# A post-norm decoder layer on eight cores: scales and row factors with fewer small VectorE steps, three more TensorE fillers, and a new order of the work

## What was changed

Five things change. (1) `WARM` asks for eight fillers behind chunk 0 instead of five. (2) `total` adds the four quarters by four matmuls of one column that accumulate into one PSUM column, instead of one matmul of four columns. (3) `scale` loses the reduction over four columns and the second reciprocal: it clips the mean, inverts it, and makes `mean_part`, the mean over 128, from PSUM. (4) `x_factors` and `y_scale` use `mean_part` with the row maximum itself, in place of multiply, reciprocal and multiply. (5) The list of steps from chunk 2 on is rearranged, with other banks and other turns of DVE and ACT; two waits are added that the new order needs (ACT's first sum of a matrix other than gate waits for all of q, k and v; the first `od` of both slots waits for v).

```diff
-WARM = (10, 5, 5)
+WARM = (10, 8, 5)
@@ layer_steps: the last steps; all lines from chunk 2 on differ in this manner
-    do(at(M1, "down", 0, 1, parts=4)[0:2], at(S1, "down", 0, 0, parts=4)[0:3], at(M1, "down", 0, 1, parts=4)[2:3])
-    do(at(O1, "yT", 1, 0), at(S1, "down", 0, 0, parts=4)[3:4], ("y_round", 1, 2), ("y_cast", 1, 2), ("y_round", 1, 3))
-    do(("y_cast", 1, 3), at(M1, "down", 0, 1, parts=4)[3:4], ("out", 0, 0), ("out", 0, 1), ("out", 1, 0))
-    do(at(S0, "yT", 1, 1), at(W1, "down", 1, 1, parts=4)[0:1], ("out_norm", 0), at(O1, "yT", 1, 2), at(M0, "yT", 1, 3))
-    do(("out", 1, 1), at(O0, "down", 1, 0, parts=4), ("out_norm", 1), at(W1, "down", 1, 1, parts=4)[1:4])
...
+    do(at(S0, "down", 0, 0, parts=4)[1:2], at(W1, "down", 0, 1, parts=4)[1:3], at(W0, "yT", 0, 3), ("y_cast", 1, 1))
+    do(at(M0, "yT", 1, 0), ("y_cast", 1, 2), ("y_cast", 1, 3), at(S0, "down", 0, 0, parts=4)[2:4], at(W0, "yT", 1, 1))
+    do(at(W1, "down", 0, 1, parts=4)[3:4], at(O0, "yT", 1, 2), at(M0, "yT", 1, 3), ("out", 0, 0), ("out", 0, 1))
+    do(at(M1, "down", 1, 0, parts=4)[0:2], ("out", 1, 0), ("out_norm", 0), ("out", 1, 1))
+    do(at(M1, "down", 1, 0, parts=4)[2:4], ("out_norm", 1), at(S1, "down", 1, 1, parts=4))
@@ scalar, abs
+                    if (k, q) == next(p for p in act_sums.names if p[0] > 0):
+                        for g in range(NG):
+                            wait_full(act, ("k", g))
...
@@ vector, scale
-                    dve.tensor_reduce(m, ps[at][:, 0:4], AX_X, ALU.add).then_inc(emptied[at], 1)
+                    link(dve.tensor_scalar(m, ps[at][:, 0:1], 1.0 / (FF * D), Q_EPS, ALU.mult, ALU.max))
+                    dve.reciprocal(w_scale[:, k:k + 1], m).then_inc(scale_ready, 1)
+                    dve.tensor_scalar(mean_part[:, k:k + 1], ps[at][:, 0:1], 1.0 / (FF * D * QB), Q_EPS / QB,
+                                      ALU.mult, ALU.max).then_inc(emptied[at], 1)
...
-                    link(dve.tensor_scalar(m, m, 1.0 / (FF * D), Q_EPS, ALU.mult, ALU.max))
-                    dve.reciprocal(w_scale[:, k:k + 1], m).then_inc(scale_ready, 1)
-                    dve.wait_ge(scale_ready, k + 1)
-                    link(dve.reciprocal(w_inv[:, k:k + 1], w_scale[:, k:k + 1]))
@@ vector, x_factors
-                    link(dve.tensor_scalar(c(1), c(1), QB, None, ALU.mult))
-                    link(dve.reciprocal(c(2), c(1)))
-                    link(dve.tensor_scalar(c(3), c(2), w_inv[:, 0:1], None, ALU.mult))
-                    dve.tensor_scalar(factor_diag[:, s, :], ident[:], c(3), None, ALU.mult).then_inc(factor_ready, 1)
-                    link(dve.tensor_scalar(c(4), c(2), w_inv[:, 1:2], FWHT_SCALE, ALU.mult, ALU.mult))
+                    dve.tensor_scalar(factor_diag[:, s, :], ident[:], c(0), mean_part[:, 0:1], ALU.mult, ALU.mult).then_inc(factor_ready, 1)
+                    link(dve.tensor_scalar(c(4), c(0), mean_part[:, 1:2], FWHT_SCALE, ALU.mult, ALU.mult))
@@ vector, y_scale
-                    link(dve.tensor_scalar(c(6), c(6), QB, None, ALU.mult))
-                    link(dve.reciprocal(c(8), c(6)))
-                    link(dve.tensor_scalar(c(8), c(8), w_inv[:, 2:3], None, ALU.mult))
+                    link(dve.tensor_scalar(c(8), c(5), mean_part[:, 2:3], None, ALU.mult))
@@ tensor, od and total
-                    if g == 0 and s == 0:
+                    if g == 0:
...
-                    ins = pe.matmul(out[:, 0:4], ones[:], abs_sum[:, k, :], start=True, stop=True)
+                    for q in range(4):
+                        ins = pe.matmul(out[:, 0:1], ones[:], abs_sum[:, k, q:q + 1], start=q == 0, stop=q == 3)
```

More of the change, by code:

```diff
@@ L126 @@
 CHOICE = ("abs", "t_round", "e_norm", "pt", "v", "aT", "x1T", "x2qT", "h1", "t2", "yT", "factor", "k_out", "q_out", "xproj")
-DVE_TURNS = {('aT', 0), ('aT', 1), ('aT', 3), ('abs', 0, 0), ('abs', 0, 1), ('e_norm', 0), ('e_norm', 1), ('e_norm', 2), ('e_norm', 3), ('factor', 1), ('h1', 0, 3), ('k_out', 1), ('k_out', 2), ('pt', 0, 0, 0), ('pt', 0, 1, 0), ('pt', 0, 1, 1), ('pt', 0, 1, 2), ('pt', 1, 1, 1), ('pt', 1, 1, 2), ('pt', 1, 1, 3), ('pt', 2, 0, 1), ('pt', 2, 1, 1), ('pt', 2, 1, 3), ('pt', 3, 0, 0), ('q_out', 2), ('q_out', 3), ('t2', 1, 2), ('t_round', 0, 0), ('t_round', 0, 1), ('t_round', 0, 3), ('t_round', 2, 0), ('t_round', 2, 2), ('v', 2), ('v', 3), ('x2qT', 0), ('xproj', 0), ('yT', 1, 0)}
+DVE_TURNS = {('aT', 0), ('aT', 1), ('aT', 3), ('abs', 0, 1), ('e_norm', 0), ('e_norm', 1), ('e_norm', 2), ('e_norm', 3), ('factor', 0), ('factor', 1), ('h1', 0, 1), ('k_out', 1), ('k_out', 3), ('pt', 0, 0, 0), ('pt', 0, 0, 1), ('pt', 0, 1, 0), ('pt', 0, 1, 1), ('pt', 0, 1, 3), ('pt', 1, 0, 1), ('pt', 1, 1, 1), ('pt', 1, 1, 2), ('pt', 2, 0, 0), ('pt', 2, 0, 1), ('pt', 2, 1, 0), ('pt', 2, 1, 1), ('pt', 2, 1, 2), ('q_out', 1), ('q_out', 2), ('q_out', 3), ('t_round', 0, 0), ('t_round', 0, 1), ('t_round', 0, 3), ('t_round', 2, 0), ('t_round', 2, 2), ('t_round', 2, 3), ('v', 0), ('v', 1), ('v', 2), ('v', 3), ('x2qT', 0), ('xproj', 0), ('yT', 0, 0), ('yT', 0, 3), ('yT', 1, 0)}
 def layer_steps():
@@ L169, in layer_steps @@
     do(at(S1, "v", 3, parts=4)[1:2], at(O0, "k", 0, parts=4)[1:2], at(O1, "q", 0, parts=4)[1:2], ("warm", 2))
-    do(at(M1, "v", 1, parts=4)[2:3], at(M0, "v", 0, parts=4)[2:3], ("wv_split", 2), ("x_split", 2), ("w_split", 2))
-    do(at(O0, "k", 0, parts=4)[2:3], ("wv_split", 3), at(S1, "v", 3, parts=4)[2:3], ("x_split", 3), ("w_split", 3))
-    do(at(M0, "v", 0, parts=4)[3:4], at(M1, "v", 1, parts=4)[3:4], at(S1, "v", 3, parts=4)[3:4], ("masks",))
+    do(("x_split", 2), at(M1, "v", 1, parts=4)[2:3], ("wv_split", 2), ("w_split", 2), ("x_split", 3), ("wv_split", 3))
@@ L173, in layer_steps @@
+    do(at(M0, "v", 0, parts=4)[2:3], ("w_split", 3), at(S1, "v", 3, parts=4)[2:3], at(M0, "v", 0, parts=4)[3:4])
+    do(at(S1, "v", 3, parts=4)[3:4], at(O0, "k", 0, parts=4)[2:3], ("masks",), at(M1, "v", 1, parts=4)[3:4])
     do(at(O1, "q", 0, parts=4)[2:4], ("q_out", 0), at(O0, "k", 0, parts=4)[3:4], ("k_out", 0), at(S1, "q", 1))
-    do(("q_out", 1), at(M1, "ms", 0, 1, 3), at(M0, "ms", 0, 1, 2), at(W1, "ms", 0, 1, 1), at(W0, "ms", 0, 1, 0))
-    do(at(S1, "k", 1), at(O1, "xproj", 1), ("k_out", 1), at(S1, "pt", 0, 1, 3), ("abs", 0, 0), at(W1, "ms", 0, 0, 1))
@@ L176, in layer_steps @@
[L176 to L220, removed]
@@ L221, in layer_steps @@
-    do(at(S0, "h2", 1, 2), at(O1, "yT", 0, 0), at(S1, "yT", 0, 1), ("y_max", 1, 0), ("y_max", 1, 1), ("y_cast", 0, 2))
-    do(at(W0, "h2", 1, 3), ("y_cast", 0, 3), ("y_max", 1, 2), ("y_max", 1, 3), at(O1, "yT", 0, 2), ("y_scale", 1))
-    do(at(O0, "yT", 0, 3), ("y_round", 1, 0), ("y_round", 1, 1), ("y_cast", 1, 0), ("y_cast", 1, 1))
-    do(at(M1, "down", 0, 1, parts=4)[0:2], at(S1, "down", 0, 0, parts=4)[0:3], at(M1, "down", 0, 1, parts=4)[2:3])
-    do(at(O1, "yT", 1, 0), at(S1, "down", 0, 0, parts=4)[3:4], ("y_round", 1, 2), ("y_cast", 1, 2), ("y_round", 1, 3))
@@ L226, in layer_steps @@
-    do(("y_cast", 1, 3), at(M1, "down", 0, 1, parts=4)[3:4], ("out", 0, 0), ("out", 0, 1), ("out", 1, 0))
-    do(at(S0, "yT", 1, 1), at(W1, "down", 1, 1, parts=4)[0:1], ("out_norm", 0), at(O1, "yT", 1, 2), at(M0, "yT", 1, 3))
-    do(("out", 1, 1), at(O0, "down", 1, 0, parts=4), ("out_norm", 1), at(W1, "down", 1, 1, parts=4)[1:4])
+    do(("q_out", 1), at(W1, "ms", 0, 1, 1), at(W0, "ms", 0, 1, 0), at(M0, "ms", 0, 1, 2), at(M1, "ms", 0, 1, 3))
+    do(at(O1, "k", 1), ("k_out", 1), ("sums_inv", 0, 1), at(S1, "xproj", 1), at(O1, "pt", 0, 1, 1))
@@ new lines, in layer_steps @@
+    do(at(O0, "pt", 0, 1, 0), ("abs", 0, 0), at(M1, "ms", 0, 0, 3), at(W1, "ms", 0, 0, 1), at(W0, "ms", 0, 0, 0))
+    do(("abs", 0, 1), at(M0, "ms", 0, 0, 2), at(S1, "xproj", 0), at(O1, "k", 3), ("k_out", 3), at(W0, "pt", 0, 0, 1))
+    do(("abs", 0, 2), at(M0, "pt", 0, 1, 2), at(M1, "pt", 0, 0, 0), at(O0, "pt", 0, 1, 3), ("abs", 0, 3))
+    do(("sums_inv", 0, 0), at(O1, "energy", 0), at(M1, "ms", 1, 0, 3), at(M0, "ms", 1, 0, 2), at(W1, "ms", 1, 0, 1))
+    do(at(W0, "ms", 1, 0, 0), at(S1, "energy", 1), at(O0, "energy", 2), at(S0, "v", 2, parts=4)[2:3])
@@ new lines, in layer_steps @@
+    do(at(M1, "total", 0), ("scale", 0), at(O1, "energy", 3), ("t_round", 0, 0), at(S0, "v", 2, parts=4)[3:4])
+    do(at(W1, "ms", 1, 1, 1), at(W0, "ms", 1, 1, 0), at(M0, "ms", 1, 1, 2), at(M1, "ms", 1, 1, 3), ("t_round", 0, 1))
+    do(("e_inv", 0), ("e_norm", 0), at(S1, "k", 2), ("t_clip", 0, 0), at(W1, "od", 0, 0), ("o", 0, 0))
+    do(at(W0, "od", 0, 1), ("k_out", 2), ("sums_inv", 1, 0), at(M0, "q", 2), ("t_round", 0, 2), ("o", 0, 1))
+    do(("q_out", 2), ("e_inv", 3), ("e_norm", 3), at(S0, "pt", 1, 1, 0), at(S1, "pt", 1, 0, 1), ("sums_inv", 1, 1))
@@ new lines, in layer_steps @@
+    do(at(O0, "pt", 1, 0, 0), at(W1, "ms", 2, 0, 1), at(W0, "ms", 2, 0, 0), at(M0, "ms", 2, 0, 2))
+    do(at(M1, "ms", 2, 0, 3), at(S1, "pt", 1, 1, 1), at(S0, "q", 3), at(O0, "od", 1, 0), ("t_clip", 0, 1))
```

(55 more changed lines are left out.)

## The computation

```python
# x: (4, 512, 512) f32, ctx: (4, 512, 256)
x = layernorm(x + causal_attention(x, w_qkv, w_o))          # 16 heads of 32
x = layernorm(x + x @ softmax((ctx Wq + bq)(ctx Wk + bk)^T)^T)  # x_m = einsum('bln,bmn->blm')
def act_quant(x):     # per row, 8 bits
    scale = 128 / clip(max|x|, 1e-5);  return clip(round(x * scale), -128, 127) / scale
def weight_quant(w):  # ternary
    scale = 1 / clip(mean|w|, 1e-5);   return clip(round(w * scale), -1, 1) / scale
gate, up = act_quant(x) @ weight_quant(w_gate).T, act_quant(x) @ weight_quant(w_up).T
h = act_quant(hadamard(silu(gate) * up))                     # 2048 wide
x = layernorm(x + h @ weight_quant(w_down).T)
```

## Baseline

| | us |
|---|---|
| median of 3 runs (146.03 to 146.59) | 146.57 |
| the profiled execution's own time | 146.0 |
| its span, slowest core (4) | 144.2 |
| spans of the eight cores | 141.7 to 144.2 |
| busy PE, core 4 | 133.8 (93%) |
| busy DVE | 107.0 (74%) |
| busy ACT | 101.4 (70%) |

### Profiler output for the unedited kernel

One profiled execution on the slowest core, in us unless ns is written; L12 is line 12 of the kernel. 1 busy time (PEld: TensorE's weight loads), 2 busy tenths in 40 slices (PEclk: granted clock), 3 DMA queues, 4 the chain that ended last, 5 costly groups with the idle time before them and its releaser, 6 DMA issues.

```text
span 144.2 us, 3285 instructions; the slowest of 8 cores (141.7 to 144.2 us)
## 1 busy us (share of the span) xinstructions
PE 133.8 (93%) x1234; PEld 106.4 (74%) x1234; DVE 107.0 (74%) x218; ACT 101.4 (70%) x184; POOL 2.8 (2%) x10
## 2 busy tenths in 40 slices
PE   7849999999999999998999999989999999999940
PEld 7729888775757687966477385838999999899930
DVE  0337842089977997878779887899998879886871
ACT  4265623366988696868689878999898798588700
POOL 0000000000000000000000010002000000000011
PEclk9995999999999999999999999999999999999995
DMA  4999989999995000191000591002940000000012
GB/s 135 221 322 309 314 288 361 329 316 348 345 329 193 2 0 0 45 377 60 0 0 0 141 382 68 0 2 41 370 177 5 0 0 5 0 0 5 0 69 77
DMA packets 5054, 20.32 MB, mean 141 GB/s; under 512 B 816, under 2 KB 1072, under 8 KB 3376
## 3 DMA queue, kind: packets, MB, share of 16 engines
q1 hardware_dynamic: 5040, 20.12, 41.7%
HBM read 19.60 MB, written 0.52 MB: 140 GB/s over the span
## 4 chain that ended last, share of the span: by engine, by line
PE 81%; DMA 5%; DVE 4%; issue 3%; ACT 3%; SPq 1%; POOLq 0%; POOL 0%; ACTq 0%; DVEq 0%
PE banks L974 10%; PE banks L922 8%; PE banks L848 6%; PE banks L850 6%; PE banks L849 6%; PE banks L996 5%; PE banks L950 5%; PE banks L986 5%; PE banks L960 5%; PE banks L909 5%; DMA w_raw<-w_qk 5%; PE banks L932 4%; PE banks L912 3%; PE banks L890 2%; PE banks L886 2%
## 5 line engine op out<-in xcount | busy, mean ns | idle before, releaser
L510 ACT ACTIVATE exps<-banks,neg_max 128x512 f32<-128x512 f32 (+1 forms) x32 | 18.2, 580 | 7.8 <-DVE neg_max L680 7.8
L680 DVE TENSOR_REDUCE neg_max<-banks 128x2 f32<-128x1024 f32 (+1 forms) x16 | 14.7, 953 | 7.1 <-PE banks L912 7.1
L922 PE MATMUL banks<-ident,exps 128*128 128x128 f32 x96 | 13.4, 276 | 0.6 <-ACT exps L510 0.6
L848 PE MATMUL banks<-xT_lo,wqkv_hi 128*128 128x512 f32 (+1 forms) x32 | 12.1, 377 | 2.0 <-DVE wqkv_lo L590 2.0
L922 PEld LDWEIGHTS banks<-ident,exps 128*128 128x128 f32 x96 | 10.8, 140 | 3.2 <-issue 2.8
L590 DVE TENSOR_TENSOR wqkv_lo<-w_raw,wqkv_hi 128x512 fp32r<-128x512 f32 (+1 forms) x8 | 7.6, 957 | 6.4 <-ACT wqkv_hi L462 5.5
L850 PE MATMUL banks<-xT_hi,wqkv_hi 128*128 128x512 f32 (+1 forms) x32 | 11.0, 343 | 0.0
L849 PE MATMUL banks<-xT_hi,wqkv_lo 128*128 128x512 f32 (+1 forms) x32 | 10.9, 340 | 0.0
L996 PE MATMUL banks<-hadamards,y1T 128*128 128x128 f32 x64 | 8.5, 279 | 0.3 <-ACT y1T L564 0.3
L863 PE MATMUL banks<-ones 128*128 128x128 f32 x40 | 7.8, 372 | 1.1 <-DVE ones L597 1.1
L848 PEld LDWEIGHTS banks<-xT_lo,wqkv_hi 128*128 128x128 f32 x32 | 6.0, 189 | 3.6 <-DVE wqkv_lo L590 2.5
(11 more groups left out here) (144 smaller groups left out, 308.6 us busy)
## 6 DMA issues: line engine op xcount, KB each, us to landing
gate_raw<-gate SPq DMA_DIRECT2D x4, 1024.0 KB, 16.5
up_raw<-up SPq DMA_DIRECT2D x4, 1024.0 KB, 20.0
down_raw<-down SPq DMA_DIRECT2D x4, 1024.0 KB, 7.8
w_raw<-w_qk SPq DMA_DIRECT2D x4, 512.0 KB, 9.0
x_raw<-x_T SPq DMA_DIRECT2D x4, 256.0 KB, 8.3
w_raw<-w_v SPq DMA_DIRECT2D x4, 256.0 KB, 8.4
wo_raw<-w_o SPq DMA_DIRECT2D x1, 1024.0 KB, 6.2
ctx_raw<-ctx_T SPq DMA_DIRECT2D x1, 512.0 KB, 12.0
```

The lines of the kernel that those rows point to most:

```text
L510: act.activation(exps[s][:, j, :], src[:, 0:Q if s == 0 else T], ACT.Exp, bias=neg_max[:, g, s, j:j + 1], accum_out=sums_of[:, g, s, j:j + ...
L680: dve.tensor_reduce(neg_max[:, g, s, j - 1:j + 1], every_bank[:, QUAD[j - 1]:QUAD[j] + 1, 0:Q if s == 0 else T], AX_X, ALU.max, negate=Tru ...
L848: pe.matmul(out, lhs[0], rhs[1], start=start, stop=False)
L922: ins = pe.transpose(out[:, at:at + P], exps[s][:, j, pos * P:(pos + 1) * P], ident[:])
```

## On the chip

The kernel now needs 0.94% more time.

The changed kernel is slower by less than 1%, with an interval that lies wholly above 1: 147.93 us median (146.79 to 149.07) against 146.58, a ratio of 1.0094 (95% interval 1.0061 to 1.0126), or 1.4 us. Single executions of one kernel fall into two groups some 1.5 us apart (the kernel before, in the runs of the experiments, at 144.0 to 144.8 and at 145.7 to 146.8 us), and in the slower group nearly always one or two cores show a mean granted clock of about 0.98, so a ratio also depends on how many executions of each group it holds. Its profiled execution took 148.07 us, with spans of 143.1 to 146.3 us; core 6 was the slowest.

The account below looks back on a forecast made before the run. The prediction took PE to bound the kernel and summed 146.57 + 0.67 (fillers) + 0.8 (totals) - 0.9 (order) - 0.2 (DVE steps) = 146.9 us, with a range of 145.3 to 148.0 us.

Parts of the forecast that it names:

- The new order of the work: Rearranged matmuls from chunk 2 on: at best removes 1.4 us of PE waits, taken as 0.9 us net saved.
- PE bounds the kernel: From the first chunk on, matmuls follow one another; PE waits only 0.6, 0.5 and 0.3 us behind the second fillers.
- Three more fillers behind chunk 0: Added PE work behind chunk 0: 0.67 us more at full clock, up to 1.3 us at half clock.
- Three totals: Each total goes from two PE instructions to eight, at least 0.056 us each; 0.8 us more, some hidden.
- The short DVE steps: Thirteen small VectorE steps dropped in scales, x_factors and y_scales, nearly all beside the path: 0.1 to 0.3 us saved.
- Slower: The sign that the changed kernel takes longer: chance 0.36, against 0.33 for the same and 0.31 for faster.
- The strongest rival: Order removes all waits, ternary weights come sooner, longer fillers prevent half clock: about 145.4 us; faster overall had 0.31.

## Looking back

### Why the prediction's range held and where its sum failed

The kernel became slower by 0.94%, about 1.4 us, and the main cause is the totals: four matmuls of one column in place of one of four columns, in each of three totals, cost 2.0 us of PE time, which PE could hide nowhere. Put into the kernel before alone, they lengthened the stretch from the first score matmul to the last down matmul from 111.54 to 113.56 us on core 3 and gave a ratio of 1.0157 (1.0077 to 1.0237). Taken out of the changed kernel, they shortened that stretch from 112.52 to 110.52 us. The new order of the work gave 1.1 to 1.2 us back, and the three fillers cost 0.67 us.

- That PE bounds the kernel, so that added PE work lands on the end: right. From the fillers behind chunk 1 to the last down matmul PE waits for 1.4 us in some 119 us before, and for 0.7 us after, and both additions showed in full.
- Three more fillers behind chunk 0 for 0.67 us: right. The set took 1.70 us in place of 1.03 on a core at full clock, and with five fillers put back the way from this set to the one behind chunk 1 was 0.65 us shorter. On the slowest cores, at half clock there, it took 3.27 us in place of 2.13, which is within the 1.3 us that the forecast allowed. The ratio with five fillers put back, 1.0064 (1.0018 to 1.011), could not tell it alone.
- Three totals for 0.8 us: this is the step that failed. It measured 2.0 us. The forecast counted the eighteen extra instructions rightly and priced them at 0.056 us each, the spacing of gate matmuls in bf16, and then took something off for hiding. But the totals are fp32 with a full set of fp32 ones as weights. From the second on their instructions start 0.112 us apart, which gives 18 x 0.112 = 2.0 us for those added. The right price was at hand in the fillers, also ones by ones in fp32: ten instructions in 1.12 us.
- The new order of the work for 0.9 us: nearly right. With fillers and totals both put back, the stretch was 110.51 us against 111.54, and what follows it was 0.12 us shorter: 1.1 to 1.2 us. Of this 0.7 us are waits, one new wait included, as forecast; the rest is a closer spacing of matmuls, which the forecast did not have. The ratio of that kernel, 0.999 (0.9894 to 1.0086), shows nothing by itself, but over its executions the median span of the eight cores was 1.1 us below before.
- The short DVE steps for 0.2 us: wrong by that much. Ten of the thirteen dropped steps, dropped alone in the kernel before, left the stretch at 111.53 us against 111.54 and the time at 0.9988 (0.9937 to 1.0039). DVE is busy for about 74% of the span, and these steps are not what PE waits for.

The sum was +0.4 us and should have been 0.67 + 2.0 - 1.15 = +1.5 us; by the stretches of core 3 it is +1.52, by the runs +1.4. The range of 145.3 to 148.0 held 147.93 only just, and that is in part luck: with the terms as they measured the forecast would have been 148.1 us, outside it. "Slower" had the largest of the three chances, but with the wrong price it had only 0.36. The strongest rival, that longer fillers keep the slowest core at full clock, did not come true: the slowest core of the changed kernel was again one whose clock fell, and the wait ahead of that fall lies in front of these fillers.

The Trainium skill, "TensorE: Matmul & The Clock Gate", section "LDWEIGHTS (loading the stationary operand)", gives a weight load in nanoseconds as its columns divided by 1.2; an estimate from that page for 128 columns is 107 ns. The trace agrees at full clock, with 0.112 us from one of these instructions to the next, of which each loads 128 columns; at half clock it does not, where the fillers of core 6 started 0.21 us apart, and the measurement decides. The same page of the Trainium skill, section "Weight-path perf modes — Fast Weight Load (FWL) and DoubleRow", says that the fast weight load is for data other than FP32. The trace agrees here too: 0.056 us for a bf16 matmul with its 128 columns of weights, 0.112 us for an fp32 instruction with as many, both at full clock.

### What to carry to other kernels

Price an added matmul by a row of the same type and the same weights, not by the number of columns that it streams: here fp32 instructions of one column, each with 128 columns of weights, started 0.112 us apart, and those of 128 columns did so too. Saving a small step on an engine that is 74% busy (DVE) by adding instructions to the one that hardly ever waits (PE) was a loss here; the four columns cost DVE one reduction of 0.16 us per scale, and adding them on PE cost 0.67 us. When whole times scatter by more than the effect, compare stretches between two fixed instructions on a core that was not disturbed: on most cores they repeated to some hundredths of a microsecond (one core in a trace could be 0.7 us off), and they told apart what the ratios left open.

### What the runs showed of the hardware that was not expected

A one-column fp32 matmul is not short. The sixteen filler instructions with 128 columns took 1.78 us, 0.111 us each. In a total of eight the second started 0.03 us behind the first, and each later one 0.112 us behind the one before. One total of the changed kernel on core 3, its weight loads (PEld) and its matmuls (start us, us):

```profile
43.98 1.09 PEld L947 LDWEIGHTS banks<-abs_sum,ones 128*128 128x128 f32 x8
44.21 0.95 PE L947 MATMUL banks<-abs_sum,ones 128*128 128x1 f32 x8
```

The first load began 0.23 us ahead of its matmul; from the second on each matmul started 0.03 us behind the start of its own load, and from there the loads started 0.11 us apart. So the weight loads set the spacing as far as these times show; they were not varied by themselves.

The granted clock of one core can fall to 1.2 GHz early on and set the kernel's time. On core 6 of the changed kernel PE did no work from 8.9 to 11.4 us, waiting for the q and k weights of chunk 0, which come by DMA and through ACT and DVE, and the clock was at half from 12.7 to 16.1 us; the fillers then took 3.27 us in place of 1.78. Windows of 1 us on that core (us, busy us of PE, PEld, DVE, ACT and POOL, PEclk, DMA share, GB/s):

```profile
10.00:11.00 1.00, 0.00 (x0) 0.00 (x0) 0.93 (x1) 0.47 (x2) 0.00 (x0) 1.00 1.13 367
...
13.00:14.00 1.00, 1.00 (x6) 1.00 (x6) 0.45 (x1) 0.52 (x2) 0.00 (x0) 0.50 0.97 340
14.00:15.00 1.00, 1.00 (x7) 1.00 (x6) 1.00 (x2) 0.90 (x2) 0.00 (x0) 0.50 1.10 313
15.00:16.00 1.00, 1.00 (x6) 1.00 (x6) 1.00 (x2) 0.36 (x2) 0.00 (x0) 0.50 1.02 281
16.00:17.00 1.00, 1.00 (x5) 0.79 (x5) 0.06 (x1) 1.00 (x2) 0.00 (x0) 0.94 0.94 368
```

The fillers that the change adds stand behind that idle stretch, so they do not fill it; fillers ahead of it were not tried. In the seven traces the clock fell early on nine of the 56 cores, each time behind such a wait of PE of 1.8 to 2.5 us; on the other cores the longest wait there was 1.9 us and mostly under 1.5. In the kernel before, the core that was hit reached its first score matmul at 27.2 us, the others at 24.9 to 25.8. By the granted clocks and spans of the eight executions of the changed kernel, the cores that are hit differ from one to the next.
